# Attention shifts joined once per group, and two query loads moved ahead

### What is the reference?

```python
h = concat([ctx, layernorm(x)], axis=1)         # 1601 + 256 = 1857 keys, 4 batches
q, k, v = layernorm(x) @ Wq, h @ Wk, h @ Wv     # 32 heads, 4 kv heads, head size 128
scores = einsum('bqhgd,bkhd->bhgqk', q, k) / sqrt(128)
out = einsum('bhgqk,bkhd->bqhgd', softmax(scores), v) @ Wo
x = x + out
x = x + quantized_ffn(layernorm(x))
```

### What was edited?

The minima of a group's four blocks are kept side by side (the buffer grows to two groups of four). The join is done once per group, after the fourth block: one operation takes the smaller of the pieces for all four blocks, a second adds the constant, which is now held four columns wide. VectorE waits for the first of them before the second. The loads of the queries of groups 2 and 3 stand right behind that of group 1, ahead of the first values.

```diff
-        mins = sb("piece_mins", [P, 2, 2], F32)
+        mins = sb("piece_mins", [P, 2, 2, UNITS], F32)
+        least_all = sb("lead_mins", [P, UNITS], F32)
-        lift = sb("shift_lift", [P, B], F32)
+        lift = sb("shift_lift", [P, B, UNITS], F32)
...
-                sp.wait_ge(m_done, UNITS * (g + 1))
+                sp.wait_ge(m_done, g + 1)
...
             load_q(1)
             sp.wait_ge(pad_zero, 1)
+            load_q(2)
+            load_q(3)
             load_v(0)
             load_k(1)
             for i in range(-LEAD, GROUPS + 1):
-                if 1 < i + 3 < GROUPS:
+                if 3 < i + 3 < GROUPS:
                     load_q(i + 3)
...
-            def row_shift(n):
-
-                g, u, b = n // UNITS, n % UNITS, n // (UNITS * HEAD * KVH)
-                dve.wait_ge(amin_done, n + 1)
-                dve.wait_ge(bmin_done, n + 1)
-                if u == 0:
-                    wait(dve, m_st[g % 2], 16 * (g // 2))
-                nc.vector.scalar_tensor_tensor(out=mrow[:, g % 2, u:u + 1], in0=mins[:, n % 2, 0:1], scalar=mins[:, n % 2, 1:2], in1=lift[:, b:b + 1],
-                                               op0=ALU.min, op1=ALU.add).then_inc(m_done, 1)
+            def row_shifts(g):
+
+                b = g // (HEAD * KVH)
+                dve.wait_ge(amin_done, UNITS * (g + 1))
+                dve.wait_ge(bmin_done, UNITS * (g + 1))
+                nc.vector.tensor_tensor(least_all[:], mins[:, g % 2, 0], mins[:, g % 2, 1], ALU.min).then_inc(least_done, 1)
+                dve.wait_ge(least_done, g + 1)
+                wait(dve, m_st[g % 2], 16 * (g // 2))
+                nc.vector.tensor_tensor(mrow[:, g % 2], least_all[:], lift[:, b], ALU.add).then_inc(m_done, 1)
...
-                        if ahead is not None:
-                            row_shift(ahead)
+                        if ahead is not None and u == UNITS - 1:
+                            row_shifts(i + LEAD)
```

More of the change, by code:

```diff
@@ L711, in attend @@
         a_done, b_done, amin_done, bmin_done = (sem(s) for s in ("lead_a_done", "lead_b_done", "min_a_done", "min_b_done"))
-        m_done = sem("row_shift_done")
+        least_done, m_done = sem("lead_min_done"), sem("row_shift_done")
         m_st = [sem(f"row_shift_stored{p}") for p in range(2)]
@@ L985, in least @@
                 dve.wait_ge((a_done, b_done)[piece], n + 1)
-                nc.vector.tensor_reduce(mins[:, n % 2, piece:piece + 1], sa[:, piece, 0:(ACOLS, BCOLS)[piece]], AX.X, ALU.min).then_inc((amin_done, bmin_done)[piece], 1)
-            def row_shift(n):
-                g, u, b = n // UNITS, n % UNITS, n // (UNITS * HEAD * KVH)
-                dve.wait_ge(amin_done, n + 1)
-                dve.wait_ge(bmin_done, n + 1)
-                if u == 0:
-                    wait(dve, m_st[g % 2], 16 * (g // 2))
-                nc.vector.scalar_tensor_tensor(out=mrow[:, g % 2, u:u + 1], in0=mins[:, n % 2, 0:1], scalar=mins[:, n % 2, 1:2], in1=lift[:, b:b + 1],
-                                               op0=ALU.min, op1=ALU.add).then_inc(m_done, 1)
+                nc.vector.tensor_reduce(mins[:, n // UNITS % 2, piece, n % UNITS:n % UNITS + 1], sa[:, piece, 0:(ACOLS, BCOLS)[piece]], AX.X, ALU.min).then_inc((amin_done, bmin_done)[piece], 1)
+            def row_shifts(g):
[6 more added lines that the diff above has]
+                nc.vector.tensor_tensor(mrow[:, g % 2], least_all[:], lift[:, b], ALU.add).then_inc(m_done, 1)
             def shifted(m):
@@ L1045, in _ @@
             dve.wait_ge(sh.scales_done, 3)
-            nc.vector.reciprocal(lift[:], sh.score_scale[:, 0:B]).then_inc(lift_done, 1)
+            nc.vector.reciprocal(lift[:, :, 0], sh.score_scale[:, 0:B]).then_inc(lift_done, 1)
             dve.wait_ge(lift_done, 1)
-            nc.vector.tensor_scalar(lift[:], lift[:], float(np.log(HEADROOM)), None, ALU.mult).then_inc(lift_done, 1)
+            nc.vector.tensor_scalar(lift[:, :, 0], lift[:, :, 0], float(np.log(HEADROOM)), None, ALU.mult).then_inc(lift_done, 1)
             dve.wait_ge(lift_done, 2)
+            for u in range(1, UNITS):
+                nc.vector.tensor_copy(lift[:, :, u], lift[:, :, 0]).then_inc(lift_done, 1)
+            dve.wait_ge(lift_done, 1 + UNITS)
             for i in range(-LEAD, GROUPS + 1):
```

### What did one profiled run look like?

How to read it: one execution, slowest core, us unless ns; L and a number is a source line. 1 busy time by engine, 2 the same in 40 slices (tenths; PEclk the granted TensorE clock), 3 DMA queues, 4 the chain that set the end, 5 groups by cost and what they waited for, 6 DMA issues and landing times.

```text
span 2383.0 us, 50764 instructions
## 1 busy us (share of the span) xinstructions
PE 2264.9 (95%) x19024; PEld 1649.7 (69%) x19024; DVE 1856.9 (78%) x2862; ACT 1534.5 (64%) x2746; POOL 1211.2 (51%) x1095
## 2 busy tenths in 40 slices
PE   8999999986999999999999999999999999989995
PEld 6888878862666666666666666666666666767774
DVE  5444433348999788899999999999999999646666
ACT  4333323334888777788888888888888888832221
POOL 1000001103776877777777777777777777820000
PEclk9999999997999999999999999999999999989997
DMA  7554335442212222222212122322122121163220
GB/s 256 159 185 143 122 103 171 145 135 50 53 44 78 53 56 67 53 53 64 57 44 73 44 57 45 72 49 53 48 70 54 48 57 28 33 197 97 88 85 30
DMA packets 254024, 197.80 MB, mean 83 GB/s; under 512 B 46516, under 2 KB 224852, under 8 KB 253812
## 3 DMA queue, kind: packets, MB, share of 16 engines
q1 hardware_dynamic: 243204, 157.58, 23.8%
q0 software_dynamic: 10608, 37.37, 5.2%
HBM read 128.68 MB, written 66.22 MB: 82 GB/s over the span
## 4 chain that ended last, share of the span: by engine, by line
PE 38%; DVE 10%; ACT 6%; issue 5%; POOL 1%; DMA 1%; another core or an unknown queue 0%; DVEq 0%; POOLq 0%; ACTq 0%; SPq 0%
PE out_acc L893 14%; PE scores_t L878 13%; PE attn_acc L1517 5%; PE lead_scores L866 4%; DVE scores_below L1006 3%; ACT probs L921 2%; DVE piece_mins L986 2%; ACT probs_t L930 2%; POOL probs_t L776 1%; DVE values_lo L1020 1%; PE heads_t_psum L1460 1%; DVE work L1393 1%; DVE row_shift L995 1%; ACT values_hi L953 0%; PE gate_up_psum L1489 0%
## 5 line engine op out<-in xcount | busy, mean ns | idle before, releaser
L776 POOL TENSOR_TENSOR probs_t<-probs,probs_t 128x512 f16<-128x512 f32 (+1 forms) x960 | 1108.3, 1163 | 392.6 <-ACT probs_t L930 374.2
L921 ACT ACTIVATE probs<-scores_below,score_scales 128x512 f32<-128x512 f32 (+1 forms) x960 | 686.2, 715 | 270.0 <-DVE scores_below L1006 232.9
L893 PE MATMUL out_acc<-values_hi,probs_t 128*128 128x129 f16 (+1 forms) x7680 | 809.5, 220 | 14.0 <-issue 7.9
L893 PEld LDWEIGHTS out_acc<-values_hi,probs_t 128*128 128x128 f16 (+1 forms) x7680 | 624.2, 97 | 132.7 <-issue 9.9
L893 PE MATMUL out_acc<-values_lo,probs_t 128*128 128x128 f16 (+1 forms) x3840 | 702.6, 218 | 0.0
L1006 DVE TENSOR_TENSOR scores_below<-scores_t,row_shifts_all 128x512 f32<-128x512 f32 (+1 forms) x960 | 648.0, 676 | 39.2 <-PE scores_t L878 24.6
L986 DVE TENSOR_REDUCE piece_mins<-lead_scores 128x1 f32<-128x1024 f32 (+1 forms) x512 | 569.5, 1114 | 53.6 <-PE lead_scores L866 46.7
L930 ACT ACTIVATE probs_t<-probs 128x512 f16<-128x512 f32 (+1 forms) x960 | 589.5, 614 | 0.0
L893 PEld LDWEIGHTS out_acc<-values_lo,probs_t 128*128 128x128 f16 (+1 forms) x3840 | 378.0, 98 | 109.6 <-issue 0.6
L878 PE MATMUL scores_t<-queries_pair,keys_pair 128*128 128x512 f16 (+1 forms) x1440 | 392.6, 382 | 9.6 <-DVE scores_below L1006 9.2
L878 PE MATMUL scores_t<-queries_pair_more,keys_pair 128*128 128x512 f16 (+1 forms) x1440 | 389.6, 379 | 8.2 <-DVE scores_below L1006 7.0
(11 more groups left out here) (172 smaller groups left out, 2091.0 us busy)
## 6 DMA issues: line engine op xcount, KB each, us to landing
queries_scratch<-q_rows SPq DMA_DIRECT2D x32, 512.0 KB, 3.0
row_shifts_all<-row_shift_scratch SPq DMA_DIRECT2D x64, 256.0 KB, 5.3
heads_scratch<-out_rows SPq DMA_DIRECT2D x64, 256.0 KB, 5.4
raw_area<-heads_scratch SPq DMA_DIRECT2D x64, 256.0 KB, 2.8
fresh_area<-keys_scratch SPq DMA_DIRECT2D x16, 929.0 KB, 7.2
values_scratch<-kv_slots SPq DMA_DIRECT2D x56, 256.0 KB
fresh_area<-values_scratch SPq DMA_DIRECT2D x16, 896.0 KB
keys_scratch<-kv_slots SPq DMA_DIRECT2D x48, 256.0 KB
```

What stands on the lines that cost most here:

```text
L776: nc.gpsimd.tensor_tensor(pt[0:n, g % 2, c, LO, :], pe_[0:n, m % ERING, :], pt[0:n, g % 2, c, HI, :], ALU.subtract).then_inc(lo_done, 1)
L893: last = nc.tensor.matmul(oacc[:, n % 2, 0:cols], pt[0:r, g % 2, c, p, u * P:(u + 1) * P], rhs[0:r, j % 2, c, 0:cols], start=c == 0 and te ...
L921: nc.scalar.activation(pe_[0:n, m % ERING, :], dt[0:n, m % DRING, :], ACT.Exp, scale=sh.score_scale[0:n, B + b:B + b + 1]).then_inc(e_done, 1)
```

### How long did it take before?

| | |
|---|---|
| median of 3 runs | 2386.09 us (2382.19 to 2386.21) |
| profiled execution | 2384.77 us, span 2383.0 us |
| busy over the span | PE 2264.9 (95%), DVE 1856.9 (78%), ACT 1534.5 (64%), POOL 1211.2 (51%) |
| busy in 1500 to 2000 us | PE 495.81, DVE 483.31, ACT 425.69, POOL 369.37 |
| busy in 530 to 560 us | PE 15.19, DVE 23.46 |
| busy in 560 to 590 us | PE 18.81, DVE 22.70 |
| weight loads of L878, idle until DVE's L1006 | 29.8 and 28.6 us over the kernel |

### Faster or slower?

About level: a run takes 0.44% less time than it did.

| | before | after |
|---|---|---|
| median | 2386.09 us (5 runs, 2382.19 to 2388.05) | 2374.15 us (5 runs, 2372.92 to 2377.67) |
| ratio to before | | 0.9956 (95% interval 0.9942 to 0.9971) |
| profiled execution | 2384.77 us, span 2383.0 us | 2377.67 us, span 2375.5 us |

The change made the kernel faster by 0.44%, about 10 to 12 us. The profiled execution of after is the longest of its five, 3.5 us above the median, so its stages are in sum that much longer than those of the median run.

The account below looks back on a forecast made before the run. Between about 600 and 2050 us TensorE was taken to set the pace, VectorE close behind. Groups 17, start 4 and first group 3 summed to 24 us less: 2362 us, range 2346 to 2379.

Parts of the forecast that it names:

- 17 us for the groups: Whole kernel: estimated gain at the end from TensorE's waits for VectorE's late subtractions, between 16.2 shown and 58.4 us.
- 3 us for the first group: First group, where VectorE alone limits: about 3 us more were to come off.
- waits of 16.2 us shown and 58.4 us of weight loads: TensorE's shown subtraction waits (9.2 + 7.0 us) and weight-load waits for the same subtraction, taken as bounds of the 17 us.
- 110 to 220 us: VectorE time regained when 256 joins, 238.9 us, give way to 128 operations: 1.7 to 3.4 us per group.
- most of a join's 0.93 us is waiting for GpSimd: Joins on VectorE: one alone takes 0.22 us; most of the 933 ns was read as waiting for GpSimd.
- 0.15 to 1.0: Cost in us of each of the 128 new 128x4 operations on VectorE, 19 to 128 us in all.
- 3 to 4 us for loading two groups' queries ahead: Start: removes VectorE's 5.7 us wait after 562.01; extra transfers ahead of the values may give 2 us back.
- The other side: Every group's end: chained pair waits for GpSimd, holds next first subtraction about 1 us; values add 5: 2395 us; slower 0.05.
- the place where the group's fifteen chunks leave one of sixteen free: Each group's slot position without a sixteenth chunk: the pair stands there, so bunching should cost nothing.

### Why was the prediction half right?

**Direction and range held, the size did not.** I forecast 24 us less; 12 us were measured. The range held because it was wide: it allowed 7 to 40 us. The main cause: the joins held TensorE up for only about 10 us in all, as its gaps right behind the coarse scores show, which fell from 13.1 to 3.1 us; and a third of these 10 us lay in groups 10 to 20, where TensorE then waited longer ahead of the products for GpSimd. With the joins changed alone the kernel gained 4.0 us (interval 1.4 to 6.7) where I had put 17 us for the groups and 3 us for the first group.

**The floor.** The usual spacings from one matmul's start to the next are 0.057 us (129 columns), 0.055 (128), 0.215 (512) and 0.14 (322). A group has 120, 60, 45 + 12 and 4 of them: 6.84 + 3.30 + 12.26 + 0.56 = 22.96 us. Before, groups 20 to 63 took 23.43 us each, so at most 0.47 us per group could come off, whatever VectorE gave back. Over 43 groups these are 20 us: the floor bounds the gain, but alone it does not refute the 17 us. The gaps say it more closely: without the gaps of more than 0.03 us beyond the usual spacing, groups 20 to 63 take 23.08 to 23.10 us each in all six traces, of both chips, and the gaps there were 14.7 us before. Two runs show the floor. With VectorE's minima over 512 columns, VectorE was busy 401 of 500 us and the groups still took 23.19 us. With GpSimd's instruction cut to 64 columns in the kernel before, the joins fell to 0.23 us and the groups took 23.27 us.

**The step that failed: 17 us taken from waits of 16.2 us shown and 58.4 us of weight loads.** I took all waits of TensorE for a subtraction as the joins' doing. Sorted by what stands before them in the traces (gaps over 0.03 us beyond the usual spacing, groups 2 to 63; "products" are the multiplications of the probabilities with the values; before and after ran on one chip, the other four on a second):

| TensorE's gap, us | before | loads moved alone | joins changed alone | after | after, minima over 512 | before, GpSimd cut to 64 columns |
|---|---|---|---|---|---|---|
| before transposed scores, right after coarse scores | 13.1 in 46 | 12.7 in 44 | 3.5 in 17 | 3.1 in 15 | 2.4 in 11 | 0.3 in 2 |
| before transposed scores, right after products | 11.8 in 37 | 8.0 in 24 | 7.6 in 20 | 12.8 in 29 | 3.0 in 8 | 13.5 in 37 |
| before products, right after transposed scores | 16.4 in 22 | 13.7 in 20 | 20.4 in 20 | 20.8 in 19 | 18.6 in 16 | 4.1 in 4 |

The first kind follows slots in which VectorE ran a join and a piece of keys or values (before, 44 of 46 have such a piece within 5 us ahead); it went, as forecast, by 10 us. The second kind is not the joins' doing: with the joins at 0.23 us, in the last column, it is as large as before, and with no join changed, in the second, it is 8.0 us. Most of it (9.9 of 11.8 us before and 11.5 of 12.3 us after, from 590 to 2035 us) follows a pause of VectorE of over 0.3 us, as a rule ahead of a minimum whose coarse scores had been ready for about 1 us. The longest one after, in the timeline:

```profile
1387.47 0.68 DVE L1009 TENSOR_TENSOR scores_below<-scores_t,row_shifts_all 128x512 f32<-128x512 f32 x1
...
1390.20 1.03 DVE L989 TENSOR_REDUCE piece_mins<-lead_scores 128x1 f32<-128x833 f32 x1 [2.05 <-remote]
...
1391.88 0.82 PE L881 MATMUL scores_t<-queries_pair_more,keys_pair 128*128 128x512 f16 x3 [1.42 <-DVE scores_below L1009]
```

**Where part of the 10 us went.** Of them, 3.3 us lay in groups 10 to 20. There the gaps before products grew from 15.6 to 20.7 us, and the stage did not get shorter (258.84 and 259.79 us). TensorE's waits in this stage as total us, times and longest us, of before (775 to 1034 us):

```profile
PE out_acc L893 <- issue: 7.4, 3, 3.4
PE scores_t L878 <- DVE scores_below L1006: 4.9, 10, 1.5
PE out_acc L893 <- ACT out_rows L938: 3.9, 6, 1.1
PE out_acc L893 <- POOL probs_t L776: 0.9, 5, 0.2
```

And of after (768 to 1030 us), where those for the subtraction are gone and those before the products (`out_acc`) took their place:

```profile
PE out_acc L896 <- issue: 10.4, 3, 3.5
PE out_acc L896 <- ACT out_rows L941: 6.3, 3, 3.4
PE out_acc L896 <- POOL probs_t L777: 0.7, 4, 0.2
```

On one chip the two halves of the change show the same: 13.6 us before products in groups 10 to 20 with the loads moved alone, 20.2 us with the joins changed alone. With GpSimd's instruction cut to 64 columns they were 4.1 us and the stage took 240.58 us, so these are in the main waits for GpSimd, which sets the pace of this stage. After some of these waits of about 3 us TensorE's granted clock fell to its lower level, 1.2 GHz, for a few us: before in two stretches of this stage (0.57 of full on average in 780 to 784 us, 0.52 in 985 to 988.5), after in four (among them 0.57 in 824 to 828 and 0.51 in 926.5 to 930). The remaining 6.7 us lie at the upper end of the interval measured, 1.4 to 6.7. By how much the second kind moves by chance can't be told from single profiles, whose long stages differ by 3 to 4 us; that stays open.

**VectorE got back less than I wrote.** I expected 110 to 220 us; its busy time fell by 83 us (1856.9 to 1773.8). The joins' 238.9 us gave way to 75 us for the pairs that replaced them, 164 us less and inside my range; but low halves of keys and values took 46 us of it back over the whole kernel, and the records of neighbouring instructions overlap: VectorE's durations add up to 113 us less, its busy time to 83. I was right that most of a join's 0.93 us is waiting for GpSimd: 82% of the joins from 620 to 2040 us end within 0.06 us of the end of a GpSimd instruction on the probabilities, the 13 that overlap none take 0.21 us, and the cut GpSimd instruction brought the mean to 0.23 us. An operation of the pair costs 0.6 us, in the middle of my 0.15 to 1.0. But I treated the wait as the join's, and it belongs to the next operation that meets GpSimd: without a join ahead of them, low halves of keys went from 0.69 to 1.08 us and of values from 0.70 to 0.99 us over groups 2 to 63, 45 us in all. The Trainium skill, page "SBUF — State Buffer", section "SBUF: two separate sides", says that a VectorE operation with two SBUF inputs and a GpSimd instruction that reads SBUF lock each other out for a whole instruction. The traces agree for VectorE's side: the subtraction, one of whose two inputs is in PSUM, takes 0.675 us before and 0.679 after beside the same GpSimd work, and 0.682 beside the cut one.

**The start was right.** I forecast 3 to 4 us for loading two groups' queries ahead, after 2 us given back by later values. With the loads moved alone the kernel gained 5.2 us (2.6 to 7.8); the start stage, from the first coarse scores to the store of the shifts of group 2, shrank by 4.4 us, and its first store came 2.3 us later after the first coarse scores (15.22 to 17.50 us), the price foreseen.

**The first group was counted twice.** I added 3 us for it although 4.9 us of TensorE's waits for subtractions lie between 520 and 600 us and so were in the 16.2 us already. The joins changed alone shortened that start stage by 1.1 us, in one profile each.

**The other side did not come.** I had priced 2395 us for the case that the pair waits for GpSimd at every group's end and holds up the next group's first subtraction by 1 us, with 5 us for later values; these terms do not add up to the 9 us more, as 1 us in each of 64 groups would be 64. About half of its operations do wait (49% of those after take over 0.4 us). But they stand at the place where the group's fifteen chunks leave one of sixteen free, and in 61 groups no gap of TensorE before transposed scores lies within 3 us behind a pair.

### What carries over to other kernels?

Before pricing an engine that "waits for VectorE", add up the limiting engine's own stream at its usual spacing; the difference to the period is the most that a faster helper can give, here 0.47 of 23.43 us. Sort the waits by what came before them, since only those behind the changed operation go away, and look at each stage by itself: where a third engine holds the stage, a wait that goes away comes back as a wait for that engine. A duration that holds a wait for another engine does not vanish with the operation: ask which operation next meets that engine.

### What was not expected of the hardware?

A wait for GpSimd stands inside the duration of a VectorE operation and not in its idle time: the same operation on 128x1 operands shows 0.2 us alone and 0.97 us on average beside GpSimd instructions of 1.16 us, and a piece of values 0.62 us beside GpSimd's cut instruction or 0.99 us beside the whole one.

VectorE pauses for 0.4 to 2.2 us although its input is ready (the longest of the kernel after is the 2.05 us up to 1390.20, where the profile names no engine as having ended it). They come at much the same places in the two kernels that run the same VectorE program: TensorE's gaps behind them end at 1063.3, 1133.3, 1203.3 and 1391.9 us in the kernel after and at 1063.2, 1132.9, 1202.6 and 1390.4 us with the joins changed alone. In the kernel before most lie elsewhere. A transfer of 16 KB on the queue that the page calls instruction starts inside the longest one, at 1389.41; but it takes 2.74 us and so ends after the pause, and such transfers come about every 12 us there, so that one of them meets a pause shows little. That these are waits for instructions is a guess, and no run tests it.
